# Token tiles written in place by two engines, instead of written once and copied by DMA

### What does this kernel compute?

```python
x = conv3x3(fake_quant(x), ternary(weight)) + bias      # x: (32, 64, 56, 56), amax over all 32 images
xn = group_norm(x, scale, bias)                         # 32 groups of 2 channels
t = xn as tokens (T, 64)
probs = softmax(t @ Wg); topw, topi = top_k(probs, 2); gates = topw / sum(topw)
routed = sum_e gates[:, e] * ((silu(t @ w1[e] + b1[e]) * (t @ w3[e] + b3[e])) @ w2[e] + b2[e])   # 8 experts, width 128
shared = (silu(t @ sw1 + sb1) * (t @ sw3 + sb3)) @ sw2 + sb2
out = x + routed + shared
```

### What was edited?

The tile `thl`, its six copies and their semaphores go. ScalarE writes the high parts straight into `toka` (partitions 0 to 63) and `tokb` (64 to 127), with one instruction for each half; VectorE writes the low parts to the other 64 partitions of each, so its operands lie on one half and its result on the other. There are twice as many such instructions, each on 64 partitions; their steps in a pass, and those of the quantisation of the image after, are set anew. The router and the first expert steps wait for the two engines instead of a DMA. In `tokb` low now lies on partitions 0 to 63 and high on 64 to 127; the rows of the weights are laid out alike for both.

```diff
-AT_HIGH, AT_LOW, AT_QUANT, AT_ROUND, AT_ROUTE, AT_LOGITS = (8, 10), (9, 10, 11, 12), (14, 15), (16, 17), 17, 18
+AT_HIGH, AT_LOW = (8, 9, 10, 11), (9, 10, 11, 12, 13, 13, 14, 15)
+AT_QUANT, AT_ROUND, AT_ROUTE, AT_LOGITS = (16, 17), (18, 19), 17, 18
-FIRST_APPLY, FIRST_HIGH, FIRST_LOW = (7, 8), (8, 10), (9, 10, 11, 12)
+FIRST_APPLY, FIRST_HIGH, FIRST_LOW = (7, 8), (8, 9, 10, 11), (9, 10, 11, 12, 13, 13, 14, 15)
...
-            def load_tok(n, par, tiles, arrived):
-                part = slice(tiles[0] * TN, tiles[1] * TN)
-                sp.wait_ge(th_done, tok_parts(n, tiles[1]))
-                sp.wait_ge(tl_done, LQ * n + tiles[1])
-                for a in range(2):
-                    sp.dma_start(tok[par][a][:, part].bitcast(F32), thl[a * C:(a + 1) * C, :, part].bitcast(F32)
-                                 ).then_inc(arrived, 16)
...
                 if p == 0:
                     store_gates(0, 0)
-                    load_tok(1, 1, (0, TILES), tok_in)
                     sp.wait_ge(gates_out, 16)
                     load_gates(0, 0, 0)
                     load_gates(0, 0, 1)
-                elif prep:
-                    load_tok(p + 1, 1 - par, (0, TILES), tok_in)
...
-            def t_high(n, j):
+            def t_high(n, par, j, a):
...
-                act.wait_ge(xn_done, tok_parts(n, (j + 1) * tiles))
-                act.activation(thi[:, part], xn[:, part], ACT.Identity, bias=gnb_sb[:, 0:1]).then_inc(th_done, 1)
+                act.wait_ge(xn_done, xn_parts(n, (j + 1) * tiles))
+                act.activation(tok[par][a][half, part], xn[half, part], ACT.Identity, bias=gnb_sb[half, 0:1]
+                               ).then_inc(th_done, 1)
...
-                dve.scalar_tensor_tensor(tlo[:, part], xn[:, part], gnb_sb[:, 0:1], thi[:, part].bitcast(F32),
+                dve.scalar_tensor_tensor(tok[par][a][(1 - a) * C:(2 - a) * C, part], xn[half, part],
+                                         gnb_sb[half, 0:1], tok[par][a][half, part].bitcast(F32),
                                          ALU.add, ALU.subtract).then_inc(tl_done, 1)
...
             for t in range(1, TILES):
                 apply(0, 0, t, first=True)
-                t_low(0, t - 1)
-            t_low(0, TILES - 1)
+                for a in range(2):
+                    t_low(0, 0, t - 1, a)
+            for a in range(2):
+                t_low(0, 0, TILES - 1, a)
...
-                if n:
-                    pe.wait_ge(tok_in, 32 * n)
-                else:
-                    for arrived in tok_first:
-                        pe.wait_ge(arrived, 32)
+                pe.wait_ge(th_done, high_parts(n, TILES, 1))
+                pe.wait_ge(tl_done, low_parts(n, TILES, 1))
```

More of the change, by code:

```diff
@@ L73 @@
 NH = len(AT_APPLY)
-LQ = len(AT_LOW)
+LQ = len(AT_LOW) // 2
 YE_RING = 12
@@ L163, with xn_parts, high_parts, low_parts @@
 TOP_LINKS = 17
-FIRST_PARTS = (0, 1), (1, 2), (2, TILES)
-def tok_parts(n, tiles):
+def xn_parts(n, tiles):
     return tiles if n == 0 else TILES + NH * (n - 1) + -(-tiles * NH // TILES)
+def high_parts(n, tiles, a):
+    return 2 * xn_parts(n, tiles) - 1 + a
+def low_parts(n, tiles, a):
+    return 2 * (LQ * n + tiles) - 1 + a
 def conv_moe(nc, x, wT, w13, w2, wg, cb, gns, gnb, b13, b2, group, ident, fold, rev, out):
@@ L247, in conv_moe @@
         xn = sb("xn", [P, POS])
-        thl = sb("thl", [P, 2, POS], F32R)
-        thi, tlo = thl[:, 0], thl[:, 1]
         tok = [[sb(f"tok{h}_{i}", [P, POS], F32R) for h in "ab"] for i in range(2)]
@@ L332, in conv_moe @@
         tl_done = sem("tl_done")
-        tok_first = [sem(f"tok_first{j}") for j in range(len(FIRST_PARTS))]
         own_used = sem("own_used")
-        tok_in = sem("tok_in")
         gn_link = sem("gn_link")
@@ L439, in _ @@
             load_oth(1)
-            for j, tiles in enumerate(FIRST_PARTS):
-                load_tok(0, 0, tiles, tok_first[j])
             def body(p, par, prep, ahead):
@@ L594, in evac @@
                                ).then_inc(conv_read, 1)
-            def t_high(n, j):
+            def t_high(n, par, j, a):
                 tiles = TILES // NH if n else 1
-                part = slice(j * tiles * TN, (j + 1) * tiles * TN)
-                act.wait_ge(xn_done, tok_parts(n, (j + 1) * tiles))
-                act.activation(thi[:, part], xn[:, part], ACT.Identity, bias=gnb_sb[:, 0:1]).then_inc(th_done, 1)
+                part, half = slice(j * tiles * TN, (j + 1) * tiles * TN), slice(a * C, (a + 1) * C)
+                act.wait_ge(xn_done, xn_parts(n, (j + 1) * tiles))
+                act.activation(tok[par][a][half, part], xn[half, part], ACT.Identity, bias=gnb_sb[half, 0:1]
+                               ).then_inc(th_done, 1)
             def x_round(n, j, first=False):
@@ L647, in _ @@
             for t in range(TILES):
-                t_high(0, t)
+                for a in range(2):
+                    t_high(0, 0, t, a)
             def silu(p, k):
@@ L701, in body @@
                     if prep and k in at_high:
-                        t_high(n, at_high.index(k))
+                        t_high(n, npar, at_high.index(k) // 2, at_high.index(k) % 2)
                     if ahead and k in AT_ROUND:
@@ L861, in apply, with t_low @@
                     if not first:
-                        dve.wait_ge(th_done, tok_parts(n - 1, TILES))
-                        dve.wait_ge(tl_done, LQ * n)
+                        dve.wait_ge(th_done, high_parts(n - 1, TILES, 1))
+                        dve.wait_ge(tl_done, low_parts(n - 1, TILES, 1))
                 dve.tensor_scalar(xn[:, part], x1[par][:, part], gmean[:, 0:1], gain[:, 0:1], ALU.subtract, ALU.mult
                                   ).then_inc(xn_done, 1)
[L868 to L873, removed]
-                dve.scalar_tensor_tensor(tlo[:, part], xn[:, part], gnb_sb[:, 0:1], thi[:, part].bitcast(F32),
+            def t_low(n, par, j, a):
+                part, half = slice(j * POS // LQ, (j + 1) * POS // LQ), slice(a * C, (a + 1) * C)
+                dve.wait_ge(xn_done, xn_parts(n, j + 1))
+                dve.wait_ge(th_done, high_parts(n, j + 1, a))
+                dve.scalar_tensor_tensor(tok[par][a][(1 - a) * C:(2 - a) * C, part], xn[half, part],
+                                         gnb_sb[half, 0:1], tok[par][a][half, part].bitcast(F32),
                                          ALU.add, ALU.subtract).then_inc(tl_done, 1)
@@ L1029, in body @@
                         apply(n, npar, at_apply.index(k))
-                    if prep and k in at_low:
-                        t_low(n, at_low.index(k))
+                    if prep:
+                        for i in range(2 * LQ):
+                            if at_low[i] == k:
+                                t_low(n, npar, i // 2, i % 2)
                     if ahead and k in AT_QUANT:
@@ L1184, in up_g @@
             def up_g(p, k, par, conv_before):
-                for j, tiles in enumerate(FIRST_PARTS):
-                    if p == 0 and k == tiles[0]:
-                        pe.wait_ge(tok_first[j], 32)
+                if p == 0 and k < TILES:
+                    pe.wait_ge(th_done, high_parts(0, k + 1, 1))
+                    pe.wait_ge(tl_done, low_parts(0, k + 1, 1))
                 if k < 2 and conv_before:
@@ L1293, in twice @@
         return np.concatenate([np.asarray(v), np.asarray(v)])
-    def for_parts(v):
-        return np.repeat(np.asarray(v), 2, axis=0)
     conv_rows = np.asarray(L0_conv_weight).transpose(1, 3, 2, 0)
@@ L1303 @@
         "wT": conv_w,
-        "w13": for_parts(w13.transpose(2, 1, 0, 3)),
+        "w13": twice(w13.transpose(2, 1, 0, 3)),
         "w2": w2.transpose(1, 0, 2),
-        "wg": for_parts(L1_conv_Wg),
+        "wg": twice(L1_conv_Wg),
         "cb": twice(L0_conv_bias)[:, None],
```

### What did one profiled run look like?

The page is one execution under the profiler, slowest core; times in us unless marked ns, Lnnn a source line. Parts: engine busy times, 40 slices in busy tenths (PEclk is TensorE's granted clock), DMA queues, the critical chain, the costliest instruction groups (busy, mean ns, idle before and its releaser), DMA issues.

```text
span 530.9 us, 8088 instructions; the slowest of 8 cores (523.8 to 530.9 us)
## 1 busy us (share of the span) xinstructions
PE 417.3 (79%) x2112; PEld 286.7 (54%) x2112; DVE 344.8 (65%) x474; ACT 248.5 (47%) x347; POOL 216.3 (41%) x202
## 2 busy tenths in 40 slices
PE   0000003899998699899998999999999999999995
PEld 0000003887665455576665666866666656666662
DVE  2669867354784389885773777367638775555555
ACT  0010000444575355436665666367646556666663
POOL 4000000300500359672364497505645963465652
PEclk9999999999999799999998999999999999999999
DMA  7999999443009508529148250470552207305500
GB/s 231 308 325 305 300 316 297 122 105 79 0 9 219 146 15 184 136 74 209 61 89 197 51 121 2 107 175 2 125 133 77 62 17 183 84 16 121 136 18 16
DMA packets 14444, 68.68 MB, mean 129 GB/s; under 512 B 3008, under 2 KB 5952, under 8 KB 12224
## 3 DMA queue, kind: packets, MB, share of 16 engines
q1 hardware_dynamic: 12592, 66.24, 46.8%
q10 hardware_dynamic: 1808, 1.93, 1.3%
HBM read 54.91 MB, written 3.61 MB: 110 GB/s over the span
## 4 chain that ended last, share of the span: by engine, by line
PE 57%; DMA 21%; DVE 11%; issue 5%; ACT 2%; SPq 1%; POOL 1%; DVEq 1%; POOLq 0%; ACTq 0%
PE slot L1180 34%; PE ye L1221 18%; DMA amring<-in_x 12%; DMA tokb<-thl 5%; PE slot L1051 4%; DMA amring<-gates_d 3%; DVE amall L729 2%; DVE prod L981 2%; DVE h L957 2%; DMA q_oth<-q_own 1%; PE aux L1115 1%; DMA gates_d<-gT 1%; ACT s L658 1%; DVE thl L874 0%; ACT mstage L670 0%
## 5 line engine op out<-in xcount | busy, mean ns | idle before, releaser
L1180 PE MATMUL slot<-toka,mw 128*128 128x392 f32 x576 | 213.2, 370 | 4.8 <-DVE h L957 3.6
L1180 PE MATMUL slot<-tokb,mw 128*128 128x392 f32 x576 | 197.0, 342 | 0.0
L658 ACT ACTIVATE s<-slot,b_sb 128x784 f32<-128x784 f32 x144 | 131.6, 914 | 94.9 <-PE slot L1180 94.5
L957 DVE SCALAR_TENSOR_TENSOR h<-slot,b_sb,s 128x784 f32<-128x784 f32 x108 | 111.6, 1033 | 94.2 <-PE slot L1180 75.5
L1180 PEld LDWEIGHTS slot<-toka,mw 128*128 128x128 f32 x576 | 108.7, 189 | 93.3 <-issue 92.9
L532 POOL TENSOR_TENSOR acc<-acc,prod 128x392 f32<-128x392 f32 x80 | 86.2, 1078 | 140.0 <-DVE prod L981 137.2
L1180 PEld LDWEIGHTS slot<-tokb,mw 128*128 128x128 f32 x576 | 109.2, 190 | 0.0
L1221 PE MATMUL ye<-h,w_sb 128*64 128x392 f32 x428 | 95.1, 523 | 4.4 <-ACT ye L670 4.0
L670 ACT ACTIVATE ye<-ye,b_sb 128x392 f32<-128x392 f32 x108 | 63.7, 589 | 35.3 <-PE ye L1221 29.6
L729 DVE TENSOR_REDUCE amall<-amring 128x1 f32<-128x1568 f32 x28 | 49.6, 1784 | 18.1 <-DMA amring<-in_x 17.6
L957 DVE SCALAR_TENSOR_TENSOR mstage<-slot,b_sb,s 128x784 f32<-128x784 f32 x36 | 37.2, 1033 | 28.6 <-PE slot L1180 27.0
(11 more groups left out here) (115 smaller groups left out, 325.6 us busy)
## 6 DMA issues: line engine op xcount, KB each, us to landing
amring<-gates_d SPq DMA_DIRECT2D x32, 784.0 KB, 10.7
amring<-in_x SPq DMA_DIRECT2D x30, 784.0 KB, 8.2
out<-acc SPq DMA_DIRECT2D x16, 196.0 KB, 2.3
q_oth<-q_own SPq DMA_DIRECT2D x8, 391.5 KB, 6.1
xin<-in_x SPq DMA_DIRECT2D x3, 784.0 KB, 8.1
toka<-thl SPq DMA_DIRECT2D x3, 784.0 KB, 6.0
tokb<-thl SPq DMA_DIRECT2D x3, 784.0 KB, 9.5
mstage<-in_w ACTq DMA_DIRECT2D x1, 1152.0 KB, 6.1
```

The lines of the kernel that those rows point to most:

```text
L658: act.activation(s_sb[k % 2][:], g_slot(k)[:, :, 0:TN], ACT.Silu, bias=b13_sb[:, expert_of(k), 0:1]).then_inc(s_done, 1)
L957: dve.scalar_tensor_tensor(h_sb[k % H_RING][:], u_slot(k)[:, :, 0:TN], b13_sb[:, expert_of(k), 1:2], s_sb[k % 2][:], ALU.add, ALU.mult).th ...
L1180: ins = pe.matmul(out[:, a, 0:TN], mw[:, expert_of(k), w, part, :], tok[par][a][:, tokens(k)], start=start, stop=not start)
```

### What were the times without the change?

| | before |
|---|---|
| time, median of 3 runs | 533.42 us (532.79 to 536.75) |
| span of the profiled execution, slowest core (core 2) | 530.9 us |
| spans of the 8 cores | 523.8 to 530.9 us |
| TensorE matmul busy | 417.3 us, 79% |
| VectorE busy | 344.8 us, 65%, 474 instructions |
| ScalarE busy | 248.5 us, 47%, 347 instructions |
| GpSimd busy | 216.3 us, 41% |
| `toka<-thl`, DMA issues | 784 KB each, 6.0 us to landing (median of the large ones) |
| `tokb<-thl`, DMA issues | 784 KB each, 9.5 us |
| `amring<-gates_d`, 32 issues | 784 KB each, 10.7 us |

### Did it help?

New time over old: 0.9762, so faster.

The kernel after takes 520.67 us (520.34 to 521.3), the kernel before beside it 534.98 us (532.79 to 536.75): a ratio on record of 0.9762, 95% interval 0.9728 to 0.9797 (it is not the quotient of the two medians, which is 0.973; the same holds for the ratios below). The profiled execution spans 519.7 us on its slowest core (core 1; 530.9 us on core 2 before). The eight cores stand closer together: 516.2 to 519.7 us, 523.8 to 530.9 us before.

A forecast was written before the change was run, and what follows sets the result against it. TensorE was taken to set the pace, stopping before the router in each pass. From 533.4 us, 5.5 us for the stops and 4 us for pass 0's gates came off, 1.5 us was added: 525.4 us, range 519.5 to 531 us.

The forecast's parts named there:

- The stops before the router: TensorE's waits for the second token copy before the router's matmuls, one per pass, 6.9 us in all; 5.5 us counted as gain.
- the gate rows of pass 0: Pass 0: gate rows queued behind two token copies take 15.44 us to land, stalling VectorE and TensorE; 4 us counted as gain.
- the added work: Added VectorE (10 us) and ScalarE (8 us) instructions, mostly in idle time; 1.5 us cost at the start and pass 0 steps 9-14.
- The way to the other side: Late conv evictions at the start and VectorE delaying hidden products, 2.5 us in each of four passes: about 534 us.
- The price of 539 us: Time given for that same way to the other side if, in addition, the gates come no earlier.

### Why the prediction got the direction and mis-sized its terms

The forecast was 525.4 us, 8 us below the 533.4 us of before; measured are 520.67 us, 2.4% below the kernel before, where 1.5% had been forecast; that lies near the lower end of the stated range, 519.5 to 531 us. The main cause is the queue: in pass 0 the token copies stood ahead of the broadcast loads of the gate rows, and VectorE, then TensorE, stopped for those. With copies of the same size put back at that place, with nobody waiting for them, the kernel took 527.27 us; with them issued behind the gate loads, 519.73 us on the same chip. That is 7.5 us, two thirds of the 11.2 us by which 519.73 us lies under the kernel before on that chip (530.88 us). The share holds for the slowest core, which sets the time, and for the order in which the copies and the wait for them were put back: in the median core the copies' place costs 60.17 - 54.82 = 5.4 us in its one stretch, and in pass 0 its cost and that of the wait overlap. With the router waiting for the copies as well the kernel took 529.33 us, 2.1 us more; the other 1.5 us up to the kernel before are not split further.

Between two common events, the first `gain` and the end, the median core gained 11.0 us where the sum had 8.0. The stops before the router gave 7.6 us for the 5.5 counted, the gate rows of pass 0 3.9 us for 4, and the added work took 0.5 us, where 1.5 had been counted. On the profiled slowest cores the gate rows gave 6.0 us.

**The gates of pass 0, counted at 4 us: right in the slowest core's idle time, but the clock after the stop was left out.** In the median core the term came out at 3.9 us, but that is luck: TensorE's idle time in this stretch fell by only about 2 us there, and its busy time by 1.6 us (the medians of the cores). On the slowest cores, from whose rows the term was read and which set the time, it was 6.0 us. There the stretch from the router's copy of image 1 to its gate rows went from 61.24 to 55.29 us. The views by windows of the kernel before and of the kernel after for this stretch and the one in front of it (start:end, length, busy us of TensorE's matmuls, its weight loads, VectorE, ScalarE and GpSimd, each with its instructions, granted clock, DMA share, GB/s):

```profile
157.06:169.94 12.88, 10.47 (x54) 7.31 (x55) 7.11 (x11) 6.66 (x11) 0.00 (x0) 1.00 0.81 193
169.94:231.18 61.24, 53.77 (x256) 33.43 (x255) 45.89 (x63) 29.68 (x42) 36.77 (x32) 0.94 0.45 113
```

```profile
158.31:169.03 10.72, 10.72 (x54) 7.19 (x54) 9.71 (x15) 5.93 (x8) 0.00 (x0) 1.00 0.50 122
169.03:224.32 55.29, 51.66 (x256) 32.09 (x255) 47.38 (x64) 30.67 (x43) 36.74 (x32) 1.00 0.52 118
```

TensorE's idle time falls from 61.24 - 53.77 = 7.5 us to 55.29 - 51.66 = 3.6 us, 3.8 us, close to the forecast. But the same 256 matmuls also take 53.77 us at a mean granted clock of 0.94 and 51.66 us at 1.00: another 2.1 us. (With the copies put back ahead of the gate loads and behind them, on one chip, the same stretch has 53.79 us at 0.95 and 51.58 us at 1.00.) In the kernel before, TensorE stopped for 4.02 us, came back at a granted clock of 0.50, the lower of its two levels, and a group of down matmuls took 1.57 us where it takes 0.88 us at full clock. The view by windows, and TensorE's timeline, of the kernel before:

```profile
179.00:182.00 3.00, 2.61 (x7) 1.43 (x8) 1.46 (x3) 1.64 (x3) 2.71 (x3) 0.50 0.15 57
182.00:185.00 3.00, 3.00 (x11) 1.67 (x10) 1.84 (x3) 0.92 (x1) 1.53 (x2) 0.57 0.00 0
185.00:188.00 3.00, 3.00 (x17) 2.13 (x16) 1.83 (x3) 1.84 (x3) 0.00 (x0) 1.00 0.00 0
```

```profile
172.86 0.88 PE L1221 MATMUL ye<-h,w_sb 128*64 128x392 f32 x4
...
179.39 1.57 PE L1221 MATMUL ye<-h,w_sb 128*64 128x392 f32 x4 [4.02 <-ACT ye L670]
...
181.39 0.53 PE L1180 MATMUL slot<-tokb,mw 128*128 128x392 f32 x1
```

The kernel with the copies put back and nobody waiting for them shows the stop and the slow matmuls again, on its slowest core:

```profile
178.64 1.57 PE L1231 MATMUL ye<-h,w_sb 128*64 128x392 f32 x4 [5.39 <-ACT ye L678]
```

The Trainium skill's page "TensorE: Matmul & The Clock Gate" (section "What's actually happening") says that the array's clock is either 1.2 or 2.4 GHz and that an idle engine falls to the lower one; the 0.50 after the stop and the 0.53 us matmuls, which take 0.34 us otherwise, agree. Not every stop brings the clock down: on core 7 of the kernel before, TensorE's timeline shows the same matmuls at full speed behind a stop of 3.40 us, and the stretch has 51.46 us of matmuls at 1.00.

```profile
175.79 0.88 PE L1221 MATMUL ye<-h,w_sb 128*64 128x392 f32 x4 [3.40 <-ACT ye L670]
```

**The stops before the router, 6.9 us, of which 5.5 us were counted: right in kind, and too low by 2.1 us.** By the medians of the cores the start gave 1.0 us, the router of image 1 2.3 us and the two later passes 1.9 + 0.5 + 1.9 = 4.3 us (the 0.5 us stand in front of the gate rows of image 2), 7.6 us together. The prediction spread the stops over the four passes, one in each; two of them lie in pass 0 (images 0 and 1), and pass 3 prepares no image. In pass 1 the clock fell here as well: 0.60 in the 3 us behind the router's stop of 1.85 us on the slowest core before. The wait in itself is smaller than that: put back on top of the queued copies it cost 2.1 us (529.33 against 527.27 us), since in pass 0 it hides entirely in the wait for the gate rows; the prediction had said that it hides there in part. Passes 1 and 2 then cost 2.7 us more than without the wait. Why the kernel before loses 4.3 us there, and not 2.7, no run settles; the two profiles need not be of one chip. In the kernel before with only the quantisation's steps moved, these stretches are 3.5 us longer than after (1.9 + 0.0 + 1.6): the 0.5 us in front of the gate rows of image 2 are not there.

**The cost of the added instructions, counted at 1.5 us: 0.5 us seen.** The last two stretches are 0.25 and 0.21 us longer, and no run says by what; elsewhere no stretch behind the first `gain` grew. VectorE is busy for 15.7 us more and ScalarE for 7.9 us more than before, but the stretch of pass 0 up to the gate rows of image 0, where VectorE was thought packed, is 30.58 us before and after. At the start, VectorE's eight writes end 7.8 us behind the first `gain` on the profiled core, where the four ended 5.6 us behind it, yet the router of image 0 comes 1.0 us earlier, as its matmuls wait for no transfer any more.

**Not in the sum: the spread of the cores.** The time is that of the slowest core. The stretch held up by the gate rows lies between 55.2 and 61.2 us on the eight cores before and between 54.8 and 55.3 us after: without the copies in the queue the spread is gone too. The span of the median core falls by 9.5 us, that of the slowest by 11.2 us.

**The way to the other side** (a late start, and VectorE delaying in each pass the experts' hidden products, which TensorE waits for) did not happen: TensorE's idle time behind VectorE's hidden products is 3.6 us before and 3.7 us after. The price of 539 us that the prediction gave it for gates that come no earlier is a slip; its own terms add up to 533.4 - 5.5 + 10 = 537.9 us.

The moved steps of the quantisation are not the cause: alone, in the kernel before, they gave 532.04 us against 530.88 us.

### What carries over to other kernels?

Where a copy that something waits for shares a queue with loads, price it twice: by the wait for it, and by what stands behind it; a transfer that nobody waits for can cost more by its place in the queue than the wait that is seen. What is queued behind a copy can be tested without touching its consumer: put the copy, unread, at another place in the queue (in the kernel before itself, where the router waits for it, that was not tried). And a stop of TensorE is priced with the matmuls behind it, read at the clock that they then get: here 2.1 us behind a stop of 4.0 us on one core, and nothing behind one of 3.4 us on another.

### What did the hardware show that was not expected?

The gate loads that VectorE waits for land in 10.83 us without the copies ahead and 15.44 us with them. SyncE also takes longer to issue loads behind copies: the four took 7.65 us in the kernel before and 3.39 us after, and with the copies put back 7.38 us behind them and 3.52 us ahead of them. Not every transfer with bytes ahead of it in the queue is held up like that: the two copies issued behind the four loads took 0.59 and 0.65 us, and what makes the difference is not shown. SyncE's timeline of the kernel before and of the kernel after:

```profile
160.53 7.65 SPq L426 DMA_DIRECT2D amring<-gates_d  x4
```

```profile
161.09 3.39 SPq L420 DMA_DIRECT2D amring<-gates_d  x4
```

The page "DMA: Bandwidth & Descriptors" of the Trainium skill (section "Queues, rings and completion order") says that each DMA engine takes the descriptors of one ring in their order; the two places of the copies, 527.27 us ahead of the loads and 519.73 us behind them, agree with it.

An instruction of VectorE on 64 partitions takes as long as on 128 (0.62 us), and writing to the other half of the partitions adds nothing to it. But the next instruction no longer starts before such a write has ended. VectorE's timeline of the kernel before and of the kernel after (start us, us):

```profile
115.92 0.62 DVE L874 SCALAR_TENSOR_TENSOR thl<-xn,gnb_sb,thl 128x392 fp32r<-128x392 f32 x1
116.45 0.48 DVE L865 TENSOR_SCALAR xn<-x,gmean,gain 128x392 f32<-128x392 f32 x1
```

```profile
119.73 0.62 DVE L864 SCALAR_TENSOR_TENSOR tokb<-xn,gnb_sb,tokb 64x392 fp32r<-64x392 f32 x1
120.39 0.48 DVE L855 TENSOR_SCALAR xn<-x,gmean,gain 128x392 f32<-128x392 f32 x1
```

Before, the normalisation starts 0.53 us behind the write's start; after, 0.66 us. The page "VectorE: DVE Perf Modes" of the Trainium skill (section "Two Vector instructions with no wait between them") says that an instruction whose inputs or output start at another group of 32 partitions than those of the one in front is held until the earlier ones have finished. The pair agrees: the write reads partitions 64 to 127, and the normalisation behind it starts at partition 0. It matters little here: of the 15.7 us by which VectorE's busy time grew, 12.6 us are the writes themselves (24.4 us for 32, 11.8 us for 16) and 1.3 us the quantisation, so that about 1.8 us are left for it (an estimate from the view by lines), and no stretch of the table shows it as time.
